# Turned attention probabilities: one plain copy by ScalarE and one masked copy by VectorE, with value differences

**Trace summary.** One profiled execution on the slowest core, in us unless ns is written; L12 is line 12 of the kernel. 1 busy time (PEld: TensorE's weight loads), 2 busy tenths in 40 slices (PEclk: granted clock), 3 DMA queues, 4 the chain that ended last, 5 costly groups with the idle time before them and its releaser, 6 DMA issues.

```text
span 462.0 us, 11742 instructions; the slowest of 8 cores (454.1 to 462.0 us)
## 1 busy us (share of the span) xinstructions
PE 404.4 (88%) x4234; PEld 276.6 (60%) x4234; DVE 396.0 (86%) x834; ACT 320.0 (69%) x992; POOL 311.3 (67%) x298
## 2 busy tenths in 40 slices
PE   0475989589969999999999999999999999799677
PEld 0363667358745885588557865786478656555332
DVE  6788869989997999899989998999898979969561
ACT  1544669989985698469846984698569875977320
POOL 4974114746885788578857785779577938856880
PEclk9997779979998999999999999999999999889997
DMA  7895301351126221752155214522442241001101
GB/s 201 274 211 132 87 2 46 81 84 68 42 52 153 55 64 43 136 127 58 36 143 133 53 42 127 149 43 52 116 110 42 61 111 47 2 2 29 69 20 68
DMA packets 45897, 38.95 MB, mean 84 GB/s; under 512 B 29888, under 2 KB 30912, under 8 KB 45840
## 3 DMA queue, kind: packets, MB, share of 16 engines
q1 hardware_dynamic: 43872, 38.03, 33.1%
q10 hardware_dynamic: 1552, 0.01, 0.2%
q0 software_dynamic: 416, 0.17, 0.2%
HBM read 15.64 MB, written 4.19 MB: 43 GB/s over the span
## 4 chain that ended last, share of the span: by engine, by line
PE 41%; DVE 19%; POOL 13%; ACT 12%; issue 11%; DMA 3%; SPq 0%; DVEq 0%; POOLq 0%; ACTq 0%
PE wide L543 27%; ACT prob L894 3%; PE ps_loc L589 3%; PE ps_pt L574 3%; POOL msum L1162 3%; DVE prob L1460 3%; DVE prob_t L1477 2%; DMA stage<-L_attn_qkv_w 2%; POOL prob L1221 2%; POOL qk_s L1150 2%; PE ps_prev L557 2%; DVE qk_s L1551 2%; POOL stage L1165 2%; PE ps_own L565 1%; ACT prob L885 1%
## 5 line engine op out<-in xcount | busy, mean ns | idle before, releaser
L894 ACT ACTIVATE prob<-prob,ebias,scales 128x128 f32<-128x128 f32 x256 | 123.3, 482 | 2.1
L1221 POOL TENSOR_TENSOR prob<-prob,pinv 128x512 f32<-128x512 f32 x64 | 66.8, 1043 | 73.8 <-DVE pinv L1469 73.8
L543 PE MATMUL wide<-xT,wqk 128*128 128x256 f16 x768 | 94.7, 283 | 4.3 <-DVE wqk L398 4.1
L543 PEld LDWEIGHTS wide<-xT,wqk 128*128 128x128 f16 x768 | 77.3, 102 | 16.0 <-DVE wqk L398 4.1
L885 ACT ACTIVATE prob<-ps_prev 128x512 f32<-128x512 f32 x60 | 35.3, 588 | 49.7 <-PE ps_prev L560 49.7
L1150 POOL TENSOR_TENSOR qk_s<-qk_f,qk_s 128x512 f16<-128x512 f32 x32 | 38.2, 1193 | 28.4 <-DVE qk_s L1551 28.3
L543 PE MATMUL wide<-wffn,yT 128*128 128x512 f16 x192 | 48.8, 410 | 3.1 <-DVE stage L1637 3.1
L1460 DVE COPY_PREDICATED prob<-own_mask,ps_own 128x512 f32<-128x512 int32 x64 | 46.7, 730 | 4.4 <-ACT prob L885 2.7
L1476 DVE TENSOR_TENSOR prob_t<-ps_pt,prev_t 128x512 f32<-128x512 f32 x64 | 42.8, 669 | 6.2 <-PE ps_pt L574 6.2
L894 ACT ACTIVATION_READ_ACCUMULATOR prob<-prob,ebias,scales 128x1 f32 x256 | 47.8, 187 | 0.0
L1464 DVE TENSOR_REDUCE negm<-prob 128x4 f32<-128x512 f32 x64 | 43.9, 686 | 2.2
(11 more groups left out here) (239 smaller groups left out, 879.3 us busy)
## 6 DMA issues: line engine op xcount, KB each, us to landing
q_st<-qk_s SPq DMA_DIRECT2D x96, 64.0 KB, 2.0
k_st<-qk_s SPq DMA_DIRECT2D x96, 64.0 KB, 2.0
xin<-L_attn_x SPq DMA_DIRECT2D x8, 512.0 KB, 4.8
stage<-L_attn_x SPq DMA_DIRECT2D x8, 512.0 KB, 4.8
y<-stage SPq DMA_DIRECT2D x16, 256.0 KB, 2.1
stage<-L_attn_qkv_w SPq DMA_DIRECT2D x4, 512.0 KB, 9.1
vals<-L_attn_qkv_w SPq DMA_DIRECT2D x1, 1024.0 KB, 16.8
prob_t<-L_attn_rkv_w SPq DMA_DIRECT2D x1, 512.0 KB, 12.3
```

Source lines behind the costliest of these rows:

```text
L543: mm = pe.matmul(outp, lhs(a, k), rhs(b, k), start=(t == 0), stop=(t == len(terms) - 1))
L894: ins = act.activation(prob[:, slot(g, s), h, :], prob[:, slot(g, s), h, :], ACT.Exp, scale=s_exp, bias=ebias[:, s % 2, h:h + 1], accum_ou ...
L1221: pool.tensor_tensor(prob[:, slot(g, s)], prob[:, slot(g, s)], pinv[:, s % 2].unsqueeze(2).to_broadcast([P, HQ, P]), ALU.mult).then_inc(no ...
```

**Starting point.**

| | before |
|---|---|
| median of 3 runs | 464.08 us (462.06 to 496.92) |
| profiled execution | 463.75 us |
| span of the slowest core in it | 462.0 us (cores: 454.1 to 462.0) |
| TensorE busy | 404.4 us, 88% |
| VectorE busy | 396.0 us, 86% |
| ScalarE busy | 320.0 us, 69% |
| GpSimd busy | 311.3 us, 67% |
| chain that ended last | TensorE 41%, VectorE 19%, GpSimd 13%, ScalarE 12%, issue 11%, DMA 3% |

**Reference program.**

```python
allowed = (dist > 0) & (dist <= w) & (k_gpos[:, None, :] >= 0)      # w = 128, blocks of 128 queries
scores = jnp.einsum('bhnqd,bhnkd->bhnqk', qb, kb) * scale
attn = jax.nn.softmax(jnp.where(allowed, scores, NEG), axis=-1)
local = jnp.einsum('bhnqk,bhnkd->bhnqd', attn, vb)
...
remote = lat_out @ rout_w + rout_b                                   # latent attention
gate = jax.nn.sigmoid(local @ gl_w + remote_h @ gr_w)
mixed = gate * local + (1.0 - gate) * remote_h
out = mixed @ out_w + out_b
```

**Change tried.** With p the merged and turned probabilities, and m the mask of the own tile, the kernel before computes (p(1-m)) V_prev + (p m) V_own. The kernel after computes p V_prev + (p m)(V_own - V_prev).

- ScalarE copies ps_pt without a mask to prob_t[.., 0], and this alone frees ps_pt. VectorE makes prob_t[.., 1] from that copy in SBUF with own_t. VectorE does this after combine of step s for step s-3; before it handled step s-2 at the end of step s.
- GpSimd makes the differences of the values, two of 128 x 512 in each group. The values of a group's second tile are written where the next group looks for its previous tile, and ScalarE's copy of them (carry) goes.
- The mix is (local - remote)(t/2 + 1/2) + remote, with t the tanh of the gate: on GpSimd one difference and one sum for each tile instead of a sum, a difference and a sum. VectorE's multiplication becomes one that adds 0.5 first.
- In the ring, FFN of tile 1 comes ahead of the latent output; VectorE's splitting of that output moves from step 6 to step 7.

The diff is cut to its core; the order in the last group is adapted in the same sense.

```diff
-        ("rq", 0, 1), ("lo", 0, 0), ("ffn", 1, -2),
+        ("rq", 0, 1), ("ffn", 1, -2), ("lo", 0, 0),
...
+        prev_vals = [[vals[:, p, 0], vals[:, p, 1]] for p in range(2)]
+        own_minus_prev = [vals[:, 0, 2], vals[:, 1, 2]]
...
-                after(pe, pt_out, STEPS * g + s + 1)
+                after(pe, pt_own, STEPS * g + s + 1)
                 if c == 0:
 
-                    after(pe, v_out, GT_TILES * g + j + 1)
-                    after(pe, v_carried, g)
+                    after(pe, v_diff, GT_TILES * g + j + 1)
                     after(pe, loc_out, GT_TILES * g + j)
                 for side in range(2):
                     for h in range(HQ):
                         f = c * P + h * HD
-                        mm = pe.matmul(ps_loc[HD * h:HD * h + HD, c * P:c * P + P], vals[:, p, j + side, f:f + HD],
+                        v = own_minus_prev[j] if side else prev_vals[p][j]
...
-                    lambda: (rq(g), latent_out(g), ffn(g, 1)),
+                    lambda: (rq(g), ffn(g, 1), latent_out(g)),
...
-            def carry(g):
-                p = g % 2
-                q = 1 - g % 2
-                if is_group(g) and is_group(g + 1):
-
-                    after(act, v_out, GT_TILES * (g + 1))
-                    after(act, pv_mm, STEPS * (g - 1) + NC)
-                    act.activation(vals[:, q, 0, :], vals[:, p, GT_TILES, :], ACT.Copy).then_inc(v_carried, 1)
+            def turned(g, p, s):
+
+                n = STEPS * g + s + 1
+                after(act, pt_mm, n)
+                after(act, pv_mm, n - 2)
+                act.activation(prob_t[:, s % 2, 0].rearrange("p h k -> p (h k)"), ps_pt[:], ACT.Copy).then_inc(pt_out, 1)
...
+                    prior = steps_of(g, p, s, 2)
+                    if is_group(prior[0]):
+                        turned(*prior)
...
-                    pool.tensor_tensor(msum[:, :, t], lo, re, ALU.add).then_inc(sum_done, 1)
-
-                    after(pool, gate_mm, n)
-                    pool.tensor_tensor(mdif[:, :, t], lo, re, ALU.subtract).then_inc(dif_done, 1)
+                    pool.tensor_tensor(msum[:, :, t], lo, re, ALU.subtract).then_inc(dif_done, 1)
...
-                    pool.tensor_tensor(msum[:, :, t], msum[:, :, t], mdif[:, :, t], ALU.add).then_inc(mix_done, 1)
+                    pool.tensor_tensor(msum[:, :, t], msum[:, :, t], rem[:, :, t], ALU.add).then_inc(mix_done, 1)
...
+            def value_diff(g, j):
+
+                p = g % 2
+                if is_group(g):
+                    after(pool, v_out, GT_TILES * g + j + 1)
+                    after(pool, pv_mm, STEPS * (g - 1) + (STEPS if j else NC))
+                    own = prev_vals[1 - p][0] if j else prev_vals[p][1]
+                    pool.tensor_tensor(own_minus_prev[j], own, prev_vals[p][j], ALU.subtract).then_inc(v_diff, 1)
...
-                         lambda: (split_y(g, 0), bias_residual(g, 0)),
+                         lambda: (value_diff(g, 0), split_y(g, 0), bias_residual(g, 0)),
...
-                         lambda: (split_mix(g, 0), split_mix(g, 1), split_x(g, 0)),
+                         lambda: (split_mix(g, 0), split_mix(g, 1), value_diff(g, 1), split_x(g, 0)),
...
-                after(dve, pt_mm, STEPS * g + s + 1)
-                after(dve, pv_mm, STEPS * g + s - 1)
-                src = ps_pt[:].rearrange("p (h k) -> p h k", h=HQ)
-                dve.tensor_tensor(prob_t[:, s % 2, 0], src, prev_t[:].unsqueeze(1).to_broadcast([P, HQ, P]), ALU.mult)
-                dve.tensor_tensor(prob_t[:, s % 2, 1], src, own_t[:].unsqueeze(1).to_broadcast([P, HQ, P]),
-                                  ALU.mult).then_inc(pt_out, 1)
+                n = STEPS * g + s + 1
+                after(dve, pt_out, n)
+                after(dve, pv_mm, n - 2)
+                dve.tensor_tensor(prob_t[:, s % 2, 1], prob_t[:, s % 2, 0],
+                                  own_t[:].unsqueeze(1).to_broadcast([P, HQ, P]), ALU.mult).then_inc(pt_own, 1)
...
-                    after(dve, pv_mm, STEPS * (g - 1) + NC)
-                    dve.scalar_tensor_tensor(vals[:, p, 1 + j, :], ring_bank(g, "v", j)[:], s_v, v_bias[:], ALU.mult,
+
+                    dst = prev_vals[1 - p][0] if j else prev_vals[p][1]
+                    after(dve, pv_mm, STEPS * (g - 1) + (NC if j else 0))
+                    after(dve, v_diff, GT_TILES * (g - 1) + j)
+                    dve.scalar_tensor_tensor(dst, ring_bank(g, "v", j)[:], s_v, v_bias[:], ALU.mult,
...
-                    dve.tensor_tensor(mdif[:, :, t], ring_bank(g, "rep", j)[:].rearrange("p (c t) -> p c t", c=NC),
-                                      mdif[:, :, t], ALU.mult).then_inc(gd_done, 1)
+                    dve.scalar_tensor_tensor(msum[:, :, t], ring_bank(g, "rep", j)[:].rearrange("p (c t) -> p c t", c=NC),
+                                             0.5, msum[:, :, t], ALU.add, ALU.mult).then_inc(gd_done, 1)
...
-                        lambda: latent_parts(g),
-                        lambda: (finish(g, 1), residual(g, 0), stats_y(g - 1, 0), residual(g, 1))]
+                        lambda: None,
+                        lambda: (latent_parts(g), finish(g, 1), residual(g, 0), stats_y(g - 1, 0), residual(g, 1))]
...
+                    prior = steps_of(g, p, s, 3)
+                    if is_group(prior[0]):
+                        part(*prior)
...
-                    prior = steps_of(g, p, s, 2)
-                    if is_group(prior[0]):
-                        part(*prior)
```

More of the change, by code:

```diff
@@ L185, in preln_block @@
         rem = stage[:, 3].rearrange("p (c t) -> p c t", c=NC)
-        mdif = rem
         HALF = KC // 2
         w_qk = stage[:]
+        prev_vals = [[vals[:, p, 0], vals[:, p, 1]] for p in range(2)]
+        own_minus_prev = [vals[:, 0, 2], vals[:, 1, 2]]
         flat_prob_t = prob_t[:].rearrange("p b a h k -> p (b a h k)")
@@ L275, in preln_block @@
         y_turned = [sem(f"y_turned{j}") for j in range(GT_TILES)]
-        qk_mm, qk_out, qk_hi, qk_lo, rq_mm, rq_out, v_mm, v_out, v_carried = map(sem, (
-            "qk_mm", "qk_out", "qk_hi", "qk_lo", "rq_mm", "rq_out", "v_mm", "v_out", "v_carried"))
+        qk_mm, qk_out, qk_hi, qk_lo, rq_mm, rq_out, v_mm, v_out, v_diff = map(sem, (
+            "qk_mm", "qk_out", "qk_hi", "qk_lo", "rq_mm", "rq_out", "v_mm", "v_out", "v_diff"))
         pool_mm, pool_hi, pool_out, rk_mm, rk_out, rv_mm, rv_out = map(sem, (
@@ L280, in preln_block @@
         prev_mm, own_mm, prev_out, own_out, max_done, ebias_done, exp_done, pinv_done, norm_done, pt_mm, pt_out, \
-            pv_mm, loc_out = map(sem, (
+            pt_own, pv_mm, loc_out = map(sem, (
                 "prev_mm", "own_mm", "prev_out", "own_out", "max_done", "ebias_done", "exp_done", "pinv_done",
-                "norm_done", "pt_mm", "pt_out", "pv_mm", "loc_out"))
+                "norm_done", "pt_mm", "pt_out", "pt_own", "pv_mm", "loc_out"))
         ls_mm, ls_out, lmax_done, lneg_done, lexp_done, lsum_done, linv_done, lnorm_done, lt_mm, lt_out, lo_mm, \
@@ L287, in preln_block @@
                 "lt_mm", "lt_out", "lo_mm", "lo_hi", "lo_out", "rem_mm", "rem_out"))
-        gate_mm, gate_out, gate_hi, gate_lo, rep_mm, sum_done, dif_done, gd_done, mix_done, m_hi, m_lo, xres_b, out_mm, \
+        gate_mm, gate_out, gate_hi, gate_lo, rep_mm, dif_done, gd_done, mix_done, m_hi, m_lo, xres_b, out_mm, \
             x2_done = map(sem, (
-                "gate_mm", "gate_out", "gate_hi", "gate_lo", "rep_mm", "sum_done", "dif_done", "gd_done", "mix_done",
+                "gate_mm", "gate_out", "gate_hi", "gate_lo", "rep_mm", "dif_done", "gd_done", "mix_done",
                 "m_hi", "m_lo", "xres_b", "out_mm", "x2_done"))
@@ L588, in attend @@
                         f = c * P + h * HD
-                        mm = pe.matmul(ps_loc[HD * h:HD * h + HD, c * P:c * P + P], vals[:, p, j + side, f:f + HD],
+                        v = own_minus_prev[j] if side else prev_vals[p][j]
+                        mm = pe.matmul(ps_loc[HD * h:HD * h + HD, c * P:c * P + P], v[:, f:f + HD],
                                        prob_t[:, s % 2, side, h, :], start=(side == 0), stop=(side == 1))
@@ L1015, in body @@
                         lambda: rq(g),
-                        lambda: carry(g)]
+                        lambda: None]
                 if g == -1:
@@ L1083, in at @@
                     return steps_of(g, g % 2, s, 0)
[L1085 to L1092, removed]
+                exps(*at(-1)), take_prev(*at(0)), exps(*at(0)), turned(*at(-2)), take_prev(*at(1)), exps(*at(1))
+                turned(*at(-1)), take_prev(*at(2)), remote(g, 0), local(g - 1, 1 - g % 2, 1), remote(g, 1)
+                exps(*at(2)), turned(*at(0)), take_prev(*at(3)), gates(g, 0), gates(g, 1), y_evicted(g, 0)
+                exps(*at(3)), take_prev(*at(4)), turned(*at(1)), y_evicted(g, 1), turned(*at(2)), latent_exps(g, 0)
```

(16 more changed lines are left out.)

**Outcome.** Change in run time: +8.3%.

| | before | after |
|---|---|---|
| median | 464.44 us (4 runs, 462.06 to 496.92) | 502.38 us (4 runs, 501.95 to 535.3) |
| ratio | | 1.0832, 95% interval 1.0778 to 1.0887: slower |
| spans of the cores in the profiled execution | 454.1 to 462.0 us | 492.2 to 500.4 us |
| VectorE busy | 396.0 us | 374.1 us |
| ScalarE busy | 320.0 us | 350.1 us |

The kernel became 8.3% slower. VectorE was relieved, by 22 us of work. TensorE has the same 4234 matmuls and yet is busy for 13 us more: its mean granted clock is 0.922 on this core against 0.952 before, and the two busy times stand in the same ratio. It is also idle for longer, 83 us of the span against 58.

What follows compares the result with a forecast made beforehand. It took TensorE to limit the middle, VectorE and ScalarE to be nearly full in the start, and GpSimd to lead the drain. Gains of 1.5 + 1 + 2 = 4.5 us took 464.1 to 459.6 us, range 454 to 465 us.

Steps and rivals of the forecast that it cites:

- The engines' loads: Middle groups: TensorE, busy 49.22 of 50 us, is the limit; at most 0.78 us in 50 winnable, 1.5 us expected.
- The step that failed: Drain: turned probabilities pass ScalarE and then VectorE, giving back about 0.6 us and leaving a gain of 2 us.
- What VectorE saved: All 64 steps: VectorE loses one pass over ps_pt, 0.67 us each, 43 us in all.
- The start: Start: VectorE and ScalarE both nearly full, so relief is largely eaten by ScalarE's load; 1 us gain expected.
- the way to a slower kernel: Start: if ScalarE alone sets the pace of the first twelve steps, its copies add 7 us, giving 471 us.
- GpSimd in the drain: Drain: GpSimd leads, 16.61 of 20 us; two differences of 1.23 and 1.22 us leave the chain, 2 us net gain.

**Why the prediction was wrong.**

It said 459.6 us; the kernel took 502.38 us. The main cause: the turned probabilities now need ScalarE and then VectorE, at fixed places in the two orders, where VectorE alone served them before. With both passes put back on VectorE, at their old places, and all the rest of the change kept, the kernel took 452.7 us, against 457.5 us for the kernel before on the same chip. The changed kernel has 498.6 us by the same measure, on a chip where the kernel before has 459.0 us; 1.5 us are taken off for that. Spans of whole kernels in this section, but for the 502.38 us, are medians over the cores whose granted clock was within 0.02 of the kernel's highest, and times of groups are of one such core of each kernel.

- **The engines' loads.** The prediction said that TensorE limits the middle at 49.22 of 50 us, so that relief of VectorE is worth at most 0.78 us in 50, and it counted on 1.5 us of gain. That reading of the limit holds: with the two passes back on VectorE, TensorE reached 49.74 of 50, and the groups 2 to 6 took 235.2 us against 236.3 before, with VectorE hardly relieved (46.41 us in 50 against 47.08). The failure was to take this ceiling on the gain for the whole matter. The new path had no term for the middle; with it TensorE was busy for 47.33 of 50 us, and the groups 2 to 6 took 243.7 us.
- **The step that failed.** "The turned probabilities now pass ScalarE and then VectorE, which gives about 0.6 us of it back." That priced the new path by the length of one copy, once, in the drain, and at nothing in every other stretch. The last group and the drain lost 22.4 us (72.2 to 94.6; the medians of the eight cores give 19 us), and with the copies put back on VectorE in the last group alone, and its first mask set in front, they took 71.9 us. The copy is at its forecast length, 0.59 us, but it stands behind the exponentials of a step, and in two steps of the chain 1.62 us of them end just before the copy starts. Why the last group pays most was not tried by itself; it has less other TensorE work to fill a wait, 59.8 us in 72.2 before the change against 49.22 in 50 in the middle.
- **The mask's place was passed over.** VectorE masks step s-3 behind combining step s, which needs the scores of step s. TensorE's product of step s-3, which had its data one step earlier, now waits for scores of its own step. At the start of the last group, where it stands right behind those scores and the mask also behind a normalisation that waits for GpSimd, that was one wait of 5.17 us. With the mask ahead of the combining, in the last group at the very front, and nothing else altered, the kernel took 482.3 us, about 15 us less, 6.5 of them from the start of the last group on.
- **What VectorE saved.** Forecast 43 us, measured 22 us (396.0 to 374.1). The forecast took one pass away and left the other at what it cost from PSUM, 679 ns on average. From SBUF it took 947 ns on average, 17 us more in 64 masks, 680 ns at its shortest and 2497 ns at its longest. The 17 masks with no GpSimd instruction beside them took 680 to 693 ns; the other 47 began while a GpSimd instruction ran and ended 0.54 to 0.61 us after it. Read from PSUM at the same place all took 679 to 693 ns, and about 5 us of the kernel's time came back. GpSimd's normalising went from 1043 to 1136 ns on average with the change, and was at 1060 ns with the mask read from PSUM. The Trainium skill, page "SBUF — State Buffer", section "SBUF: two separate sides", says that a VectorE instruction with two SBUF inputs and a GpSimd instruction that reads SBUF shut each other out: the one that starts first keeps the shared port for the whole instruction. By that rule a mask waits for the end of the GpSimd instruction it meets, and the trace agrees, in those 47 masks.
- **The start.** Forecast 1 us of gain. The groups 0 and 1 lost 10.4 us (3.7 and 6.7). The prediction named ScalarE's load there as the way to a slower kernel and gave it 7 us; that size is near, but it was held for unlikely, and alone it reached only 471 us. With both passes back on VectorE the two groups took 83.8 us, against 85.8 before and 96.2 with the change, so it is the new path that costs here too. How the 10.4 us divide is not settled: about 4 us came back with the mask's place, and moving ScalarE's weight work ahead of its copy in group 1 brought nothing, so that ScalarE's load is not shown to be the cause.
- **GpSimd in the drain.** Two differences of 1.23 us were to go from the path, 2 us of gain after the copy's 0.6. That gain is not shown. With all the rest kept and the copies back on VectorE, the last group and the drain took 71.9 us, against 72.2 us before, at about the same mean granted clock in that stretch (0.94 and 0.95). Of what this kernel gained, 4.8 us in all, one core of each shows 2.0 in the groups 0 and 1, 1.1 in the groups 2 to 6 and 0.3 behind them; the gain was not divided among the mix, the value differences, the ring order and ScalarE's missing carry.

So of about 40 us of loss (498.6 less 1.5 for the chip, less 457.5), the last group and the drain made 19 to 22 us, some 6.5 of them by the mask's place, and the mask's place in the groups before made 7 to 8 us more. Some 9 us stay when both are mended and the groups 0 to 6 still have the ScalarE copy and the mask from SBUF (466.3 against 457.2 us); the mask's source is most likely part of them. It was worth about 5 us by itself, and in the kernel with both mended the mask took 1089 ns on average, more than in the changed kernel. Part of the loss behind the start of the last group lies in TensorE's clock: the mean granted clock from there on was 0.82, against 0.95 before, and TensorE was busy for 71.3 us there against 59.8, while with the copies back on VectorE in this group the clock was 1.00 up to 450 us. That the gaps brought the clock down was not tried by itself.

**What to carry to other kernels.**

When work moves from one in-order engine to another, do not price it by its duration alone: write down, for each engine, what stands before the moved piece in its order, and what each waiting engine has behind it. A consumer that needed one engine and now needs two gets the later of the two places, at every step; here that cost about 40 us, half of it in the last group and the drain, for 64 copies of 0.59 us. An engine that is busy for 93% may be no limit at all: with both passes back on VectorE, and VectorE busy for 46.41 us in 50, TensorE ran at 49.74.

**What the runs showed of the hardware.**

- A VectorE mask of 128 x 512 f32 took 679 to 693 ns with one input in PSUM and 680 to 2497 ns with both in SBUF. Of the latter, the 47 of 64 that began while a GpSimd instruction ran ended 0.54 to 0.61 us after it; the 17 with none beside them took 680 to 693 ns. Replacing the source gave back only about 5 us of the kernel's time.
- ScalarE's copy from PSUM to SBUF of 128 x 512 f32 took 590 ns on average, VectorE's 653 to 694 ns (672 on average).
- Much the same matmuls of the last group and drain (588 and 567 recorded) kept TensorE busy for 71.3 us in the changed kernel, at a mean granted clock of 0.82, and for 59.8 us in the kernel before, at 0.95.
